# Four graph layers on eight cores: small loads, row sums and folding moved earlier, fine halves of a layer's sums moved last

## The diff under test

- Layer 0's W1 is issued ahead of adjacency tile 1, and TensorE multiplies by it around tile 1 instead of after it.
- The rows with b1, b2 of layer 1 and with gamma and beta of layer 2 are issued early from ScalarE's queue and prepared before the first ReLUs; the fold of gamma into the weights follows the first two hidden products.
- Row sums: VectorE makes two more of its additions before the hidden products and the last between their operands; TensorE's sixteen passes come in two parts.
- Two runs of four filler matmuls are gone, one run of seven is six.
- Second products run right behind their turns; layer 2's sums take coarse by coarse and fine by coarse first, and the products with adjL come later and last. The fine halves of most tiles move later in VectorE's order.
- Layer 0's last sum is three additions in place of one reduction, and ScalarE copies its support in place of VectorE.

```diff
+            sp_.dma_start(w0[:, 0:G0 * E0], t_in["w10"]).then_inc(w10_in, 16)
             tile(1)
-            sp_.dma_start(w0[:, 0:G0 * E0], t_in["w10"]).then_inc(w10_in, 16)
...
-            for row in (0, LOROW):
-                sp_.dma_start(b1in[row:row + 1, 0:HID], t_in["L1_gnn_b1"].partition_broadcast(1)).then_inc(bias_in, 16)
-                sp_.dma_start(b1in[row:row + 1, HID:], t_in["rows"][HID:HID + D].partition_broadcast(1)).then_inc(bias_in, 16)
...
-            sp_.dma_start(gb_row[:, :], t_in["rows"][HID + D:HID + 3 * D].partition_broadcast(1)).then_inc(l2_in, 16)
...
-            def row_sums():
+            def gamma_beta():
                 pe.wait_ge(l2_in, 16)
+                pe.wait_ge(ones_ready, 1)
                 for i in range(2):
                     last = mm(acc2[0][:, i:i + 1], gb_row[:, i * D:(i + 1) * D], ones[0:1, 0:1], start=True, stop=True)
                 last.then_inc(gb_mm, 1)
+            def row_sums(ks):
                 pe.wait_ge(summed_whole, NB - 1 - HALVED)
-                for k in range(NB):
-                    last = mm(acc2[1][:, k:k + 1], blk(rowsum, k), ones[:, 0:1], start=True, stop=True)
+                for k in ks:
+                    last = mm(acc2[0][:, k:k + 1], blk(rowsum, k), ones[:, 0:1], start=True, stop=True)
                 last.then_inc(rs_mm, 1)
...
-            def a2_tile(g, j):
+            def a2_main(g, j):
                 pe.wait_ge(v2_hi, j + 1)
-                pe.wait_ge(lo_ready, LOWS.index(j) + 1)
-                last = split_mm(acc2[g][:, :], blk(v2H, j), blk(v2L, j), half(adjH[:, j, :], g), half(adjL[:, j, :], g),
-                                j == 0, j == NB - 1, v2_lo, j + 1)
-                if j == NB - 1:
-                    last.then_inc(a2_mm, 1)
+                mm(acc2[g][:, :], blk(v2H, j), half(adjH[:, j, :], g), start=j == 0, stop=False)
+                pe.wait_ge(v2_lo, j + 1)
+                mm(acc2[g][:, :], blk(v2L, j), half(adjH[:, j, :], g), start=False, stop=False)
+            def a2_fine(g, js, last):
+                for j in js:
+                    pe.wait_ge(lo_ready, LOWS.index(j) + 1)
+                    pe.wait_ge(v2_hi, j + 1)
+                    done = mm(acc2[g][:, :], blk(v2H, j), half(adjL[:, j, :], g), start=False, stop=last and j == js[-1])
+                if last:
+                    done.then_inc(a2_mm, 1)
...
             layer0_gather()
             layer0_bias()
-            keep_busy(turn, 7)
-            a1_tile(1, 0)
-            a1_tile(1, 1)
+            gamma_beta()
             spread_eps()
+            keep_busy(turn, 6)
             layer0_hidden(0)
...
             layer0_hidden(1)
+            a1_tile(1, 0)
+            layer0_hidden(2)
+            layer0_hidden(3)
+            a1_tile(1, 1)
+            layer0_hidden(4)
             a1_tile(2, 0)
-            for g in range(2, G0):
-                layer0_hidden(g)
             a1_tile(2, 1)
+            layer0_support()
             pe.wait_ge(eps_ready, 1)
             for k in EARLY:
                 eps_tile(k)
-            layer0_support()
             a1_split(3)
+            for k in LATE:
+                eps_tile(k)
             layer0_spread()
             a1_split(4)
-            for k in LATE:
-                eps_tile(k)
             for j in (6, 7):
                 a1_tile(j, 0)
                 a1_tile(j, 1)
-            a1_split(5)
+            a1_split(5, (0,))
             eps_tile(0)
             a1_tile(0, 0)
+            a1_split(5, (1,))
             a1_tile(0, 1)
-            keep_busy(turn, 4)
             hidden(0)
             hidden(1)
-            keep_busy(turn, 4)
+            fold_weights()
+            row_sums(range(0, ROWS_A))
             hidden(2)
-            for s in range(1, NB):
-                hidden_turn(s - 1)
-                if s == 2:
-                    row_sums()
-                if s + 2 < NB:
-                    hidden(s + 2)
-                if 4 <= s < NB - 1:
-                    a2_tile(0, s - 4)
-                    xn_turn(s - 4)
-                if s == NB - 1:
+            hidden_turn(0)
+            second(0)
+            hidden_turn(1)
+            row_sums(range(ROWS_A, NB))
+            hidden(3)
+            second(1)
+            hidden_turn(2)
+            hidden(4)
...
+            for k in range(3, NB):
+                hidden_turn(k)
+                if k + 3 < NB:
+                    hidden(k + 3)
+                if k >= 6:
+                    a2_main(0, k - 3)
+                second(k)
+                if k < 6:
+                    a2_main(0, k - 3)
+                xn_turn(k - 3)
+                if k == 3:
+                    a2_fine(0, [0], False)
+                if k == 6:
+                    a2_fine(0, [3], False)
                     pe.wait_ge(ws_done, 1)
-                    a2_tile(1, 0)
-                second(s - 1)
-                if s == 3:
-                    fold_weights()
...
-            hidden_turn(NB - 1)
-            a2_tile(0, 3)
-            xn_turn(3)
-            second(NB - 1)
-            a2_tile(1, 1)
-            a2_tile(0, 4)
-            xn_turn(4)
+                    a2_main(1, 0)
+                if k == 7:
+                    a2_fine(0, [1, 4], False)
+            a2_main(0, 5)
+            xn_turn(5)
+            a2_fine(0, [2, 5], False)
+            a2_main(1, 1)
             self_part(0)
             self_part(1)
-            a2_tile(0, 5)
-            xn_turn(5)
-            a2_tile(1, 2)
-            a2_tile(0, 6)
+            a2_main(1, 2)
+            a2_main(0, 6)
             xn_turn(6)
+            a2_main(1, 3)
             self_part(2)
             xn_turn(7)
-            a2_tile(0, 7)
-            a2_tile(1, 3)
+            a2_main(0, 7)
+            a2_fine(0, [6, 7], True)
+            a2_main(1, 4)
+            a2_main(1, 5)
             neighbour_part(0)
             neighbour_part(1)
             self_part(3)
-            for j in (4, 5, 6, 7):
-                a2_tile(1, j)
+            a2_main(1, 6)
+            a2_main(1, 7)
+            a2_fine(1, range(NB), True)
             neighbour_part(2)
             neighbour_part(3)
...
+            act.dma_start(b1in[0:LOROW + 1:LOROW, 0:HID], t_in["L1_gnn_b1"].partition_broadcast(2)).then_inc(bias_in, 16)
+            act.dma_start(b1in[0:LOROW + 1:LOROW, HID:], t_in["rows"][HID:HID + D].partition_broadcast(2)).then_inc(bias_in, 16)
+            act.dma_start(gb_row[:, :], t_in["rows"][HID + D:HID + 3 * D].partition_broadcast(1)).then_inc(l2_in, 16)
...
+            act.wait_ge(bias_in, 32)
+            act.wait_ge(b1_clear, 1)
+            a(b1hi[LOROW:, :], b1in[LOROW:, :], ACT.Copy).then_inc(b1_hi, 1)
+            a(b1R[0:1, :], b1in[0:1, :], ACT.Copy).then_inc(b1_done, 1)
             act.wait_ge(ln1_shift, 1)
             for k in EARLY:
                 relu1(k)
...
+            split_hi(3)
+            split_hi(4)
+            act.wait_ge(l0_s2, 1)
+            a(s20[0:N0, 0:HB, :].rearrange("m g d -> m (g d)"), turn[0:N0, :], ACT.Copy)
+            a(s20[0:N0, HB, :], mlp[0:N0, 0:D], ACT.Copy).then_inc(l0_s2c, 1)
+            for j in (5, 2, 6):
                 split_hi(j)
             act.wait_ge(w1_in, 16)
             a(w1H[:, :], w1[:, :], ACT.Copy).then_inc(w1_hi, 1)
             split_hi(7)
...
-            act.wait_ge(bias_in, 64)
-            act.wait_ge(b1_clear, 1)
-            a(b1R[0:1, :], b1in[0:1, :], ACT.Copy).then_inc(b1_done, 1)
-            a(b1hi[LOROW:, :], b1in[LOROW:, :], ACT.Copy).then_inc(w1_hi, 1)
...
             square(0)
             square(1)
             silu(0)
+            silu(1)
+            hidden_copy(0)
             square(2)
-            for s in range(1, NB + 3):
-                if s <= NB:
-                    k = s - 1
-                    act.wait_ge(turn_mm, k + 1)
-                    if k >= 1:
-                        act.wait_ge(w2_mm, k)
-                    a(sT[:, :], turn[:, :], ACT.Copy).then_inc(sT_copied, 1)
-                if s < NB:
-                    silu(s)
-                if s + 2 < NB:
-                    square(s + 2)
-                if s >= 3:
-                    v2_high(s - 3)
-                if s == 5:
+            hidden_copy(1)
+            silu(2)
+            square(3)
+            hidden_copy(2)
+            silu(3)
+            square(4)
+            square(5)
+            for k in range(3, NB + 2):
+                if k < NB:
+                    hidden_copy(k)
+                if k + 1 < NB:
+                    silu(k + 1)
+                if k + 3 < NB:
+                    square(k + 3)
...
-            add_half(0, 0)
-            add_half(0, 1)
...
+            dve.wait_ge(gb_mm, 1)
+            v.tensor_copy(gb[:, :], acc2[0][:, 0:2]).then_inc(gb_done, 1)
+            v.tensor_copy(wn[:, D:], ident[:, D - 1:])
+            dve.wait_ge(gb_done, 1)
```

(153 more changed lines are left out.)

## What the kernel has to compute

```python
# layer 0: five groups of the first 25 nodes, two normalised graph convolutions
h = _graph_conv(x_g, adj_g, W1[g], b1[g])        # 128 -> 256, relu(norm_adj @ (x @ W) + b)
out_g = _graph_conv(h, adj_g, W2[g], b2[g])      # 256 -> 128
fused = fused.at[:, idx, :].add(norm_w[g] * out_g)
# layer 1: W1 is 128 x 512, W2 is 512 x 128
agg = epsilon * x + adj @ x
out = silu(rmsnorm(agg @ W1 + b1, rms_weight)) @ W2 + b2
# layer 2: d_out, d_in are column and row sums of adj
xn = layernorm(x) * gamma + beta
L = eye - s_out[:, None] * adj * s_in[None, :]
out = softplus(xn @ W_self + (L @ xn) @ W_neigh)
# layer 3
out = relu(norm_adj @ (x @ W.T + b))
```

## The kernel as it stood

| | us |
|---|---|
| median of 3 runs | 101.19 (100.91 to 102.01) |
| the profiled execution | 100.25 |
| its span in the trace, slowest core | 98.1 |
| the other cores' spans | 96.6 to 98.1 |
| TensorE busy | 88.6 (90%) |
| VectorE busy | 73.5 (75%) |
| ScalarE busy | 53.2 (54%) |
| GpSimd busy | 28.6 (29%) |

### Its profile

The page is one execution under the profiler, slowest core; times in us unless marked ns, Lnnn a source line. Parts: engine busy times, 40 slices in busy tenths (PEclk is TensorE's granted clock), DMA queues, the critical chain, the costliest instruction groups (busy, mean ns, idle before and its releaser), DMA issues.

```text
span 98.1 us, 1594 instructions; the slowest of 8 cores (96.6 to 98.1 us)
## 1 busy us (share of the span) xinstructions
PE 88.6 (90%) x482; PEld 69.4 (71%) x482; DVE 73.5 (75%) x257; ACT 53.2 (54%) x122; POOL 28.6 (29%) x54
## 2 busy tenths in 40 slices
PE   4999999999999999999979789979999889679950
PEld 3677567967656778989949467868788569558930
DVE  5735783889979989842999999998529889943591
ACT  0650891799293379403783574327748896471210
POOL 0053400000230052251405239312200597487000
PEclk9999999999999999966999999999999999999997
DMA  2999999999920000000000000000000000000033
GB/s 51 179 273 302 330 301 364 328 339 207 165 102 0 0 0 3 0 0 0 7 0 0 0 0 3 0 0 0 7 0 0 0 0 0 0 7 3 0 107 107
DMA packets 4408, 7.81 MB, mean 80 GB/s; under 512 B 391, under 2 KB 2733, under 8 KB 4400
## 3 DMA queue, kind: packets, MB, share of 16 engines
q1 hardware_dynamic: 3704, 7.38, 26.4%
q10 hardware_dynamic: 696, 0.34, 1.3%
HBM read 7.19 MB, written 0.52 MB: 79 GB/s over the span
## 4 chain that ended last, share of the span: by engine, by line
PE 57%; DVE 26%; issue 6%; POOL 6%; ACT 4%; ACTq 0%
PE turn L248 11%; PE acc L261 9%; DVE adjL L729 6%; POOL rs L1111 5%; PE acc L252 5%; PE acc L255 5%; PE acc L253 4%; PE mlp L373 3%; DVE u L942 2%; PE hid L308 2%; PE acc L353 2%; PE turn L319 2%; DVE w L1057 2%; PE acc L276 2%; DVE v2L L929 2%
## 5 line engine op out<-in xcount | busy, mean ns | idle before, releaser
L252 PE MATMUL acc<-adjH,v2H 128*128 128x512 f32 (+1 forms) x46 | 18.0, 390 | 1.9 <-ACT v2H L612 1.8
L255 PE MATMUL acc<-adjH,v2L 128*128 128x512 f32 (+1 forms) x46 | 16.8, 366 | 1.3 <-DVE v2L L929 1.3
L253 PE MATMUL acc<-adjL,v2H 128*128 128x512 f32 (+1 forms) x46 | 16.3, 354 | 0.0
L1111 POOL TENSOR_TENSOR rs<-ve,power 128x2 f32<-128x2 f32 (+3 forms) x7 | 6.5, 927 | 27.0 <-DVE ve L764 18.0
L248 PE MATMUL turn<-still 128*128 128x512 f32 x30 | 11.4, 530 | 1.5 <-DVE still L779 1.5
L255 PEld LDWEIGHTS acc<-adjH,v2L 128*128 128x128 f32 x46 | 8.6, 188 | 4.6 <-DVE v2L L929 2.6
L252 PEld LDWEIGHTS acc<-adjH,v2H 128*128 128x128 f32 x46 | 8.7, 189 | 3.9 <-ACT v2H L612 2.2
L564 ACT ACTIVATE adjH<-raw 128x1024 fp32r<-128x1024 f32 x8 | 8.4, 1054 | 3.1 <-DMA raw<-in_adjT 3.1
L729 DVE TENSOR_TENSOR adjL<-raw,adjH 128x1024 fp32r<-128x1024 f32 x8 | 9.7, 1212 | 0.3 <-ACT adjH L564 0.3
L248 PEld LDWEIGHTS turn<-still 128*128 128x128 f32 x30 | 7.4, 256 | 3.5 <-DVE still L779 1.5
L373 PE MATMUL mlp<-weights,sT 128*128 128x128 f32 x64 | 9.7, 299 | 0.0
(11 more groups left out here) (191 smaller groups left out, 189.2 us busy)
## 6 DMA issues: line engine op xcount, KB each, us to landing
raw<-in_adjT SPq DMA_DIRECT2D x8, 512.0 KB, 13.5
w<-in_w SPq DMA_DIRECT2D x2, 640.0 KB, 10.6
weights<-in_weights SPq DMA_DIRECT2D x1, 448.0 KB, 16.3
out<-w SPq DMA_DIRECT2D x3, 128.0 KB, 1.9
x<-in_x ACTq DMA_DIRECT2D x1, 256.0 KB, 3.2
w<-in_L_gnn_W SPq DMA_DIRECT2D x1, 256.0 KB, 15.0
rows<-in_rows SPq DMA_DIRECT2D x1, 256.0 KB, 14.7
x<-in_x SPq DMA_DIRECT2D x1, 192.0 KB, 4.5
```

The costliest lines, as they stand in the source:

```text
L252: mm(dst, sH, mH, start=start, stop=False)
L253: mm(dst, sH, mL, start=False, stop=False)
L255: return mm(dst, sL, mH, start=False, stop=stop)
L1111: return gp.tensor_tensor(dst, src, power[0:dst.shape[0], 0:n], ALU.pow)
```

## Timing with the edit

Slower: a run takes 11.1% more time than it did.

The changed kernel takes 113.85 us (median; 111.97 to 114.48) against 101.44 us before: 1.111 times as long, interval 1.078 to 1.144.

What follows compares the result with a forecast made beforehand. The prediction took TensorE to set the pace where the change acts, with VectorE holding up its last stretch. It summed 101.2 - 3.4 + 1.2 = 99.0 us and predicted 98.9 us, range 96.9 to 100.9.

Steps and rivals of the forecast that it cites:

- The small row lands late: Start: gamma and beta queued behind the identity, landed by about 10.2 us, needed near 9.2; tile 1 about 1.2 us late.
- The clock behind the wait: Start: early idle time drops the clock for a stretch, 1.8 us more; counted only on the slower side.
- the opposite case: Small rows 2 us late, early clock drop 1.8 us, later dip stays, waits refill fillers' time: 102.5 us; slower 0.08.
- The middle shortens by 3.4 us: From 32.2 to 71.1 us: 5.1 us at best, less 1.0 for returning waits and 0.7 for the clock.
- VectorE's removed work: Early turns: fine halves of 1.21 us each leave, so perhaps 1.5 of TensorE's 2.2 idle us go.
- The old slow stretch: Second products after row sums, clock 0.75 on average: 3.7 us would be 1.9 at full clock, saving 1.8 us.
- The fillers: Between 32.2 and 71.1 us: two runs of four filler matmuls removed, saving 1.8 us, though they partly hide waits.
- The last part: End of the kernel: the last fetches, the third layer and the output stay the same.

Runs made afterwards that it cites:

- both edits: Changed kernel with sixteen fillers in the early wait and ScalarE's coarse halves (v2H) one turn earlier: median 101.6 us, 1.011 times the kernel before.

## Afterwards

### Why the prediction was wrong

The forecast was 98.9 us, faster, and the kernel got 11% slower. The main cause is at the start: TensorE waits for a small load, its clock falls to half, and the new order of its work keeps it there, for about 14 us on five of the eight cores. On the slowest core the first part, up to the last neighbour sum of layer 1, ends 9.3 us later than before. Second to it is a ring of waits between engines in the middle part, 4.8 us.

- **The small row lands late: right in kind, too small.** The forecast put the gamma and beta row behind the 64 KB identity in ScalarE's queue and gave 1.2 us for it. In the changed kernel the row took 7.3 us from issue on the slowest core and TensorE stood idle for 3.4 to 4.3 us on six cores, 0.8 to 1.3 us on two. The Trainium skill, in "DMA: Bandwidth & Descriptors", section "Issuing engines are not separate DMA queues", says that DMAs issued by different engines run on the same sixteen DMA engines and interleave. The trace agrees: these were 98% busy in that wait with the tiles' traffic, 314 GB/s.
- **The clock behind the wait: left out of the sum, and this is the step that failed.** It stood only in the opposite case, at 1.8 us and 102.5 us in all (the terms named there add up to about 103.5). Around the wait the granted clock went from 1.00 (2.4 GHz) to 0.50 (1.2 GHz) on seven cores, and five of them stayed there for about 14 us. One core kept full clock after a wait of 1.3 us and ended its first part at 32.5 us; one that waited 2.1 us longer ended at 41.3. So some 6.7 of the 8.8 us are clock. With sixteen filler matmuls in the wait, and the row multiplied no earlier, seven of eight cores kept full clock and ended at 33.3 to 34.9 us; the eighth ended at 37.2 us. The five executions of that kernel took 106.1 to 110.4 us, against 112.0 to 114.5 us for the change. The Trainium skill says in "TensorE: Matmul & The Clock Gate", Part 1, that the throttled state is the default and activity releases it. The trace agrees in part: on seven cores 0.50 comes with the idle time, but how long it lasts does not follow the idle time. With the same start, one core waited 0.5 us and stayed at half for 13.7 us, and one waited 3.05 us and stayed there for 3.4 us.
- **The products around tile 1: not priced at all.** The change puts layer 0's products of 25 columns ahead of and between those of tile 1. The gamma and beta row alone, added to the kernel before, also brought the drop, but for 3.4 or 6.8 us on five cores and a time of 103.2 us. The whole change with tile 1's products put ahead of layer 0's again had full clock by 19 us on every core, where five cores had it only at 25 to 27 us, and took 109.6 us. So the new order around tile 1 about doubles the drop. It can bring one by itself, too: with the wait filled and the ring opened, the clock of one core still fell for 3.4 us. Why the drop is long on one core and short on another with the same order stays open.
- **The middle shortens by 3.4 us: wrong sign.** It got 4.8 us longer (45.8 to 50.6 us on the core measured). The step that was missed is in ScalarE's new loop over the blocks: the coarse half (v2H) of block k-2's operand for layer 2 moved behind the square of the next turn, while VectorE still asks for it in turn k. VectorE waited 1.7 to 1.8 us for it in each of two turns, 4.5 us in all, and these turns were 4.4 us apart. With that one instruction a turn earlier they were 2.8 us apart, the middle took 44.9 us, and the kernel 108.6 us. The forecast read VectorE's removed work (two or more fine halves out of the turns) and did not follow its waits through the new order of ScalarE.
- **The old slow stretch: right, but worth less. The fillers: worth nothing.** The stretch at 42 to 46 us with the clock at half is gone. It was 3.4 us long, not 3.7, and the seven cores with it took 45.3 to 46.3 us for the middle, against 44.8 us on the one without, so it cost about 0.5 to 1.6 us and not 1.8. Moving the gamma and beta row alone removed it: all cores then took 44.0 us for the middle at full clock, with the fillers still in. In the changed kernel a slow stretch came back on five cores, at 72 us on the slowest, where eight second products took 1.81 us. With v2H put right there was none, yet the middle took 44.9 us. The 1.8 us of fillers taken out gave nothing: with the wait filled and v2H put right, TensorE of the slowest core waits 0.8 us for VectorE where the first of them had stood, 0.7 us for ScalarE's copy of the first turn, and 0.7 us for VectorE's weighting, itself behind the power on GpSimd.
- **The last part: right.** 19.6 us before and after.

With the fillers in the early wait and v2H a turn earlier, the kernel took 101.6 us, 1.011 times the kernel before (1.004 to 1.018). What remains, about 1 us, is the late start: the row is multiplied behind the sixteen fillers at 11.6 to 12.9 us, and the first part ends at 33.4 to 34.9 us in place of 32.0. That split was read from the trace and not tested by itself. It was also not tried how the kernel fares with the b1 row back in its old place: ScalarE waited for it to 10.8 us on the slowest core, ahead of its first ReLUs.

### What to carry to other kernels

A load of a kilobyte issued behind others is not early; before a multiplication on it goes ahead of the main work, read from the trace when its neighbours in the queue land on every core, since the slowest sets the time. Idle time of TensorE has a second price, the clock behind it, and it can be several times the wait. When one engine's order in a software pipeline is shifted by a turn, follow each consumer's wait around the loop: work taken off the busiest engine brings nothing if a ring of waits has closed.

### What the runs showed of the hardware

- With the same kernel and much the same wait the clock fell on one core and not on another. In the run with the row alone one core waited 1.5 us and kept full clock, another waited 1.8 us and ran at half for 7 us. In the changed kernel core 4 waited 4.0 us and was back at full clock by 18 us, cores with similar waits only at 25 to 27 us.
- One small load landed between 9.4 and 12.9 us on the eight cores of one execution, so the fillers that hide a wait on it differ from core to core: sixteen were too few on one core of eight, where the clock fell for 6.8 us after a wait of 0.25 us.
- TensorE can be busy all the time and still lose its clock: with the wait filled and the coarse halves a turn earlier, the slowest core was busy for 4.00 of 4.00 us from 16 to 20 us, in the products around tiles 1 and 2, at a granted clock of 0.67.
- The row alone, with its multiplications and the fold taken out of the loop of blocks, also rid the middle of its slow stretch: 44.0 us at full clock, against 45.8 on core 5 before and 44.8 on core 3, which had no slow stretch. That gain was hidden under the drop that the row's wait caused at the start. With the whole change and both edits the middle took 44.9 us, so the rest of the reordering won nothing there.
